# Separate tanh buffers, a band matrix built on VectorE, and a new order of the tail in a local-attention and mixture-of-experts layer

**Profiler page.** How to read it: one execution, slowest core, us unless ns; L and a number is a source line. 1 busy time by engine, 2 the same in 40 slices (tenths; PEclk the granted TensorE clock), 3 DMA queues, 4 the chain that set the end, 5 groups by cost and what they waited for, 6 DMA issues and landing times.

```text
span 3276.8 us, 32197 instructions; the slowest of 8 cores (3265.5 to 3276.8 us)
## 1 busy us (share of the span) xinstructions
PE 2635.4 (80%) x11826; PEld 1155.1 (35%) x11826; DVE 1168.3 (36%) x2370; ACT 548.8 (17%) x485; POOL 505.9 (15%) x551
## 2 busy tenths in 40 slices
PE   2666464664526899999999999769999999999995
PEld 1212121131112344444444444334444444444443
DVE  5444444444443422323323322342222322222225
ACT  2331613505221011111011110010100010010010
POOL 0000000000001122222222222112231222222220
PEclk9758577585657999999999999979999999999997
DMA  7000000000024667778769769647797696787763
GB/s 163 1 0 0 0 0 0 0 0 0 0 20 42 65 65 73 70 70 76 73 65 86 69 65 87 67 75 76 66 89 67 65 93 64 66 83 74 74 65 73
DMA packets 626200, 179.55 MB, mean 55 GB/s; under 512 B 618624, under 2 KB 619904, under 8 KB 626048
## 3 DMA queue, kind: packets, MB, share of 16 engines
q0 software_dynamic: 621488, 160.66, 52.3%
q1 hardware_dynamic: 4560, 16.84, 1.5%
HBM read 329.71 MB, written 8.39 MB: 103 GB/s over the span
## 4 chain that ended last, share of the span: by engine, by line
PE 73%; DVE 14%; ACT 6%; issue 3%; DMA 2%; DVEq 1%; ACTq 0%; SPq 0%; POOLq 0%
PE py L1006 20%; PE pg L916 12%; PE pu L932 11%; PE py L916 9%; PE py L932 9%; ACT argb L400 4%; PE psc L409 3%; DVE argb L393 3%; PE pB L488 2%; PE pq L325 2%; PE pq L344 2%; DMA wdb<-wd 1%; DVE DallA L475 1%; DVE bnb L157 1%; DVEq L62 1%
## 5 line engine op out<-in xcount | busy, mean ns | idle before, releaser
L1006 PE MATMUL py<-hpr,wdb 128*128 128x512 bf16 x3168 | 705.1, 384 | 54.1 <-DVE hpr L955 40.0
L1006 PEld LDWEIGHTS py<-hpr,wdb 128*128 128x128 bf16 x3168 | 310.5, 99 | 438.4 <-issue 83.7
L916 PE MATMUL pg<-xm_fm,wgb 128*128 128x512 bf16 x1728 | 395.6, 382 | 3.0 <-DVE cwb L864 3.0
L409 PE MATMUL psc<-argb,vspb 128*16 128x512 bf16 x512 | 226.9, 595 | 205.1 <-ACT argb L400 205.1
L932 PE MATMUL pu<-xm_fm,wub 128*128 128x512 bf16 x1728 | 390.6, 379 | 0.0
L902 POOL DMA_DIRECT2D wgb<-wg x176 | 156.2, 887 | 1517.0 <-DVE x L600 922.1
L916 PE MATMUL py<-xm_fm,wgb 128*128 128x512 bf16 x1440 | 325.5, 379 | 0.0
L932 PE MATMUL py<-xm_fm,wub 128*128 128x512 bf16 x1440 | 325.5, 379 | 0.0
L947 DVE TENSOR_TENSOR t1b<-sgb,pu 128x1024 bf16<-128x1024 bf16 x108 | 131.9, 1222 | 527.1 <-PE pu L932 527.1
L1024 DVE SCALAR_TENSOR_TENSOR yfm<-py,yfm 128x1024 f32<-128x1024 f32 x128 | 156.8, 1225 | 454.6 <-PE py L1006 444.5
L400 ACT ACTIVATE argb<-argb 128x2048 bf16<-128x2048 bf16 x128 | 242.8, 1908 | 421.6 <-DVE argb L393 405.2
(11 more groups left out here) (122 smaller groups left out, 1357.4 us busy)
## 6 DMA issues: line engine op xcount, KB each, us to landing
wgb<-wg POOLq DMA_DIRECT2D x176, 256.0 KB, 5.3
wub<-wu POOLq DMA_DIRECT2D x176, 256.0 KB, 5.4
wdb<-wd POOLq DMA_DIRECT2D x128, 352.0 KB, 6.7
x<-x SPq DMA_DIRECT2D x4, 2048.0 KB, 26.3
out<-osc SPq DMA_DIRECT2D x16, 512.0 KB, 2.6
wgb<-wgs POOLq DMA_DIRECT2D x22, 256.0 KB, 5.5
wub<-wus POOLq DMA_DIRECT2D x22, 256.0 KB, 5.7
wdb<-wds POOLq DMA_DIRECT2D x16, 352.0 KB, 6.5
```

Source lines behind the costliest of these rows:

```text
L409: e.matmul(psc[0:16, 0:512], vsp[:, c * KW * KW + k * KW: c * KW * KW + (k + 1) * KW], tanb[i][:, ci * 512:(ci + 1) * 512], start=first, s ...
L916: last = e.matmul(gb[:, gg * 512:(gg + 1) * 512], wgb[sl][:, c * 128:(c + 1) * 128], xm_fm[:, c * T + tof + gg * 512: c * T + tof + (gg + ...
L1006: last = e.matmul(pbank[pyn][:, gg * 512:(gg + 1) * 512], wdb[sl][:, ic * 128:(ic + 1) * 128], hpr[:, ic * TH + gg * 512: ic * TH + (gg + ...
```

**Old kernel.**

| | before |
|---|---|
| median of 3 runs | 3279.12 us (3277.14 to 3280.96) |
| the profiled execution's own time | 3300.05 us |
| span of the profile, slowest core | 3276.8 us |
| spans of the 8 cores | 3265.5 to 3276.8 us |
| TensorE matmul busy | 2635.4 us, 80% |
| VectorE busy | 1168.3 us, 36% |
| ScalarE busy | 548.8 us, 17% |
| chain that ended last | PE 73%, DVE 14%, ACT 6%, issue 3%, DMA 2% |

**Computes.**

```python
# attention over a window of 16 neighbours, then a mixture of 8 experts (2 chosen) and a shared one
def attn(inputs, w1, w2, v):                    # inputs is the layer norm of x
    x_pad = jnp.pad(inputs, ((0, 0), (pl, pr), (0, 0)))
    idx = jnp.arange(T)[:, None] + jnp.arange(16)[None, :]
    local_proj = (x_pad @ w2)[:, idx]
    q = inputs @ w1
    score = jnp.squeeze(jnp.tanh(local_proj + q[:, :, None, :]) @ v, -1)
    weight = jax.nn.softmax(score, axis=-1)
    return jnp.einsum('btk,btkh->bth', weight, x_pad[:, idx])
...
x = x + layernorm(attn(layernorm(x), w1, w2, v))
x = x + layernorm(moe(layernorm(x), w_router, wg, wu, wd, wg_s, wu_s, wd_s))
```

**Patch.** Three things are changed. The tanh writes to two buffers of its own, and the sum that fills a buffer waits only for the tanh that last read it. The band matrix of a block is built in SBUF by VectorE alone: a clear of 128 x 384, then for each of the 16 offsets a drain and one scaled identity added at a shifted place; the 16 matmuls, their PSUM bank, the copy out of it and the constant `iwb` go. The thunks of the tail come in another order: a block's band matrix and its transposes are emitted before the statistics of the block before it.

```diff
--- before.py
+++ after.py
@@ -113,7 +113,6 @@
 
         x2 = en(nc.sbuf_tensor("x2", [128, TT * H], F32))
         idf = en(nc.sbuf_tensor("idf", [128, 128], F32))
-        iwb = en(nc.sbuf_tensor("iwb", [128, 448], BF16))
         idb = en(nc.sbuf_tensor("idb", [128, 128], BF16))
         onesb = en(nc.sbuf_tensor("onesb", [128, 128], BF16))
         vsp = en(nc.sbuf_tensor("vspb", [128, HC * KW * KW], BF16))
@@ -138,8 +137,6 @@
         ev_x = ev_xq[-1]
         ev_id = P.add("sync", lambda e: e.dma_start(out=idf[:], in_=d_id),
                       inc="dc", inc_amt=16)
-        P.add("gpsimd", lambda e: e.dma_start(out=iwb[:], in_=d_iw),
-              inc="dgc", inc_amt=16)
         P.add("gpsimd", lambda e: e.dma_start(out=idb[:], in_=d_id),
               inc="dgc", inc_amt=16)
         P.add("gpsimd", lambda e: e.dma_start(out=onesb[:], in_=d_ones),
@@ -195,8 +192,7 @@
             pjw = aen(nc.sbuf_tensor("pjw", [128, HC * 768], BF16))
             GW = min(4, HC)
             argb = [aen(nc.sbuf_tensor(f"argb{i}", [128, GW * 512], BF16)) for i in range(2)]
-            tanb = argb
-            DallA = aen(nc.sbuf_tensor("DallA", [128, KW * 128], BF16))
+            tanb = [aen(nc.sbuf_tensor(f"tanb{i}", [128, GW * 512], BF16)) for i in range(2)]
             scf = aen(nc.sbuf_tensor("scf", [16, 512], F32))
             sct = aen(nc.sbuf_tensor("sct", [128, 64], F32))
             wts = aen(nc.sbuf_tensor("wts", [128, 4 * KW], F32))
@@ -249,7 +245,6 @@
             ev_s_sct = None
             ev_s_smx = None
             ev_s_bbuf = None
-            ev_dallA_free = None
             zscr_free = [None]
             ev_q = ev_pj = None
             ev_sctv = None
@@ -394,8 +389,7 @@
                                 argb[i][:, ci * 512:(ci + 1) * 512],
                                 pjw[:, c * 768 + 121 + k: c * 768 + 121 + k + 512],
                                 qw[:, c * 512:(c + 1) * 512], op=A.add),
-                                waits=[ev_q_sp, ev_pj_sp, argb_free[i],
-                                       tanb_free[i]],
+                                waits=[ev_q_sp, ev_pj_sp, argb_free[i]],
                                 inc="v" if ci == GW - 1 else None)
                         evth = P.add("scalar", lambda e, i=i: e.activation(
                             tanb[i][:], argb[i][:], AF.Tanh),
@@ -466,39 +460,22 @@
 
                 def t_ub(blk, ui):
                     def f():
-                        nonlocal ev_dallA_free
-
-                        def dbuild(e, blk=blk):
+                        def ub(e, blk=blk, ui=ui):
+                            e.memset(uwide[ui][:], 0.0)
                             last = None
                             for k in range(KW):
+                                off = k + 121
                                 wcol = wts[:, blk * KW + k: blk * KW + k + 1]
-                                last = e.tensor_scalar(
-                                    DallA[:, k * 128:(k + 1) * 128], idb[:],
-                                    wcol, None, op0=A.mult)
+                                e.drain()
+                                last = e.scalar_tensor_tensor(
+                                    uwide[ui][:, off: off + 128], idb[:], wcol,
+                                    uwide[ui][:, off: off + 128],
+                                    op0=A.mult, op1=A.add)
                             return last
-                        evd = P.add("vector", dbuild,
-                                    waits=[ev_wt, ev_idb, ev_dallA_free],
-                                    inc="v")
+                        state[f"ub{blk}"] = P.add(
+                            "vector", ub, waits=[ev_wt, ev_idb, uw_free[ui]],
+                            inc="v")
                         P.drain("vector")
-
-                        def ummA(e):
-                            last = None
-                            for k in range(KW):
-                                s0_ = 39 - k
-                                last = e.matmul(
-                                    pB[0][:, 0:384],
-                                    DallA[:, k * 128:(k + 1) * 128],
-                                    iwb[:, s0_: s0_ + 384],
-                                    start=(k == 0), stop=(k == KW - 1))
-                            return last
-                        evm = P.add("tensor", ummA,
-                                    waits=[evd, ev_iw, ev_pB_free[0]], inc="t")
-                        ev_dallA_free = evm
-                        ev = P.add("vector", lambda e, ui=ui: e.tensor_copy(
-                            uwide[ui][:], pB[0][:, 0:384]),
-                            waits=[evm, uw_free[ui]], inc="v")
-                        ev_pB_free[0] = ev
-                        state[f"ub{blk}"] = ev
                     return f
 
                 def t_band_tr(blk, tau, kaps, ui):
@@ -605,16 +582,23 @@
                         P.drain("vector")
                     return f
 
-                thunks = []
+                per = []
                 for blk in range(4):
                     tau = b0 + blk
                     kaps = [kp for kp in (tau - 1, tau, tau + 1) if 0 <= kp < TT]
                     ui = blk % 2
-                    thunks.append(t_ub(blk, ui))
-                    thunks.append(t_band_tr(blk, tau, kaps, ui))
-                    for ki, kp in enumerate(kaps):
-                        thunks.append(t_band(blk, ki, kp, tau, len(kaps), ui))
-                    thunks.append(t_stats(blk, tau))
+                    mm = [t_band(blk, ki, kp, tau, len(kaps), ui)
+                          for ki, kp in enumerate(kaps)]
+                    per.append((t_ub(blk, ui), t_band_tr(blk, tau, kaps, ui),
+                                mm, t_stats(blk, tau)))
+                thunks = [per[0][0], per[0][1], per[1][0]]
+                for blk in range(4):
+                    thunks.extend(per[blk][2])
+                    if blk + 1 < 4:
+                        thunks.append(per[blk + 1][1])
+                    if blk + 2 < 4:
+                        thunks.append(per[blk + 2][0])
+                    thunks.append(per[blk][3])
                 thunks.append(t_rstd())
                 for blk in range(4):
                     thunks.append(t_x2(blk, b0 + blk))
```

**Forecast.** Attention fills roughly the first 930 us; ScalarE was to pace the score loop, VectorE's own sum to limit the tail. Terms 27 + 55 + 40 + 25 = 147 us, shaded to 139, gave 3140 us, 8 in 10 between 3085 and 3195.

**Effect.** Faster: a run takes 3.5% less time than it did.

The changed kernel takes 3164.57 us in the median of 10 executions (lowest 3162.59), against 3280.75 us for the kernel before beside it; the ratio is 0.9646 (0.9634 to 0.9659), 116 us less. Some executions of either kernel were disturbed, at a lower clock on one die, up to 3591 us; ratios here are of undisturbed ones alone, and so are the times given for the experiments. The forecast was 3140 us, between 3085 and 3195.

The account below looks back on a forecast made before the run.

Parts of the forecast that it names:

- the broken ring: Score loop: tanh, four matmuls, add and next tanh take 5.61 us for two groups; a second buffer pair frees the add.
- The first two terms: Score loops: about 27 us over the first span's 32 groups, some 55 us over 24 groups in each later span.
- to stay serial: Three later spans: some eight groups gain nothing, because VectorE's residual add waits in order for ScalarE.
- the pace that was forecast: Score loop with separate tanh buffers: 1.95 to 2.0 us a group, ScalarE's 1.92 us setting the pace.
- the 82 that were forecast: Score loops: the gains of 27 us in the first span and 55 us in the three later ones, taken together.
- The terms for the build, 40 us: Window builds, 16 blocks: VectorE held 5.5 us a block instead of about 8, 2.5 us less each, 40 us in all.
- the freed TensorE with the new order, 25 us: Attention tail: TensorE loses 76 us of matmuls and statistics go behind the next block's build; 25 us allowed.
- The way to the other side: Projections: drained steps of 0.5 us or more starve them, TensorE's clock drops, about 3290 us; chance of slower 0.04.
- 65: Attention part outside the score loops: 40 us for the build plus 25 us for freed TensorE and new order.
- the main term: Score loops: separate tanh buffers let the add wait for the tanh alone, 27 us plus 55 us gained.

**Why the prediction was right, and where its terms were off.**

**The outcome's main cause is the broken ring in the score loop.** With tanh written in place, VectorE could refill a buffer only after the matmuls had read it, so tanh, four matmuls, sum and tanh went round one behind the other, 5.61 us for two groups. With separate tanh buffers alone, old build and old order kept, the kernel took 3168 to 3170 us of the 3279 before, and the four score stages fell from 434.8 to 337.4 us. With the build and the order changed but the tanh in place, it took 3267 us; with all three changes it takes 3164.6.

**The first two terms, 27 us for the score stage of the first span and 55 for those of the later three, named the right mechanism and were too small: 97.7 us came.** The groups of each later span that were to stay serial, put at eight, were eight to ten. The step that was off is the pace of the others, taken as 1.95 to 2.0 us a group because tanh, matmuls and hand-overs were still to close a ring over two groups. The loop settled at 1.80 us, because TensorE's clock came up with it. Before, TensorE idled 0.85 to 1.03 us between runs of four matmuls and was granted 0.52 of full speed, in substance the 1.2 GHz level. With the separate buffers the first groups still ran so, 4.0 us for two, which is the pace that was forecast; after eight matmuls in a row (3.57 us) and an idle gap of only 0.45 us the next ones sped up, four took 1.02 us at a granted clock of 1.00, and ScalarE alone set the pace. The Trainium skill (TensorE: Matmul & The Clock Gate, What's actually happening) says that the gate has these two states and that recent activity releases the throttle; the trace agrees, at 0.52 and 1.00. An estimate from these rows: 2.01 less 1.80 us, over the 32 groups of the first span and 22 to 24 in each later one, makes some 21 of the 97.7 us the clock's and leaves some 77 for the broken ring at the old clock, near the 82 that were forecast. Separate buffers at the low clock throughout were not run.

**The clock is a part of this, not the cause.** With two matmuls that nobody reads added to each group and the tanh still in place, the clock rose to 0.96 and the kernel took 3234 us: a turn of 4.77 us, 2.38 us a group, 45 us in all. The 110 us of the separate buffers alone came in no run with the tanh in place.

**The terms for the build, 40 us, and for the freed TensorE with the new order, 25 us, are the ones that failed: 3.8 and 4.5 us came.** These are parts of the attention stretch, the time from the first sum of the score loop to the first expert-weight load, 811.1 us before; the 3.8 us hold the new build and the freed TensorE together, beside separate buffers and with the old order, and the 4.5 us the new order on top. In the time of the whole kernel the 3.8 us do not show. As to the build, each step was put at 0.32 us from the 250 ns of one scaling. The fused multiply-add takes 353 ns, and with the drain ahead of it 16 of them take 6.77 us, 0.43 us from start to start. With its clear a block holds VectorE for 7.2 us, not 5.5; the old way, scalings, matmuls and copy, took 7.7 to 8.8 us. That leaves some 0.5 to 1.6 us a block and not 2.5.

**Two things ate the rest of these gains.** With the old build's 76 us of matmuls went some of TensorE's clock: with separate buffers and the old order in both, the windows stages were granted 0.84 to 0.86 with the old build and 0.79 to 0.81 with the new one, and the projections went from 393 and 379 to 416 and 421 ns a matmul. TensorE's idle time for the build grew as well, from 85.0 to 114.2 us; whether the missing matmuls or the longer waits lowered the clock was not separated. And the order put a block's statistics behind the 7.2 us build of the block after next, so TensorE waited 55 us for the PSUM banks of the band product; with the statistics ahead of that build, this wait fell to 16 us and the attention stretch by 6.4 us.

**The two parts do not add up.** Buffers alone take 107.3 us from the attention stretch, build and order alone 15.4, all three 115.7. With the buffers the score loop hands TensorE over at full clock, and the windows stages with the last tail get 12 us shorter with nothing in them changed. Most of that is one thing: the kernel issues 12 filler matmuls, whose results nobody reads, behind each score loop, and these fell from 20.6 to 11.0 us over the four loops. The prediction had nothing for this. With the tanh in place the new build and order shorten the same stages by as much, 377.1 to 364.8 us. All three changes make it 359.1, 18.1 us less. So the two gains overlap; why by just this much was not tried.

**The way to the other side did not happen, but part of its mechanism did.** It had drained steps of 0.5 us or more starve the projections, drop TensorE's clock there and double three spans of 40 us, to 3290 us. Steps of 0.43 us came near; the clock fell in the first windows stage from 0.81 to 0.76, not to half throughout, no stage doubled, and the score stages outweighed it.

The range held because two errors of opposite sign met. By stages, the score loop gave some 16 us more than its 82, and the rest 18 in place of 65, 47 us less. By changes it is starker: the buffers alone, put at 82 us, took 107 us off the attention stretch, and build and order, put at 65, added 8 to that. The mechanism of the main term was right; that the sum came within 25 us of the forecast is in part luck.

**What to carry to other kernels.**

An in-place operation between two engines ties the refill of a buffer to the last reader of the result: read one turn of the chain, and if it holds three engines in a row, the input and the output want buffers of their own; here that alone was worth 110 us. Work taken off an engine is worth what the next wait leaves of it, and a dependent chain of small VectorE steps costs the full length of each step and the drain, not the pace of independent ones. Look at TensorE's granted clock before a loop is sized: here 45 us could be had, with the ring unbroken, by keeping the engine busy, and where 76 us of matmuls went, the matmuls that stayed got slower.

**What the runs showed of the hardware that was not expected.**

- Adding matmuls that nobody reads made the kernel faster: 2 more to each group's 4 took it from 3279 to 3234 us, because the granted clock in the first score stage rose from 0.54 to 0.96 and four score matmuls took 1.02 in place of 1.87 us.
- Much the same idle gaps went with either level of the clock. With the tanh in place, runs of 1.87 us and gaps of 0.85 to 1.03 us stayed at a granted clock of 0.52 over 75 us; with separate buffers, once it had risen, runs of 1.02 us and gaps of 0.78 us stayed at 1.00 over 45 us.
- Sixteen scalings of 128x128 on VectorE, each recorded at 251 ns, take 2.69 us (0.16 us apart, overlapped); sixteen multiply-adds of 353 ns, each behind a drain, take 6.77 us (0.43 us apart).
- Tanh, recorded at 1.90 us, is 1.80 us from start to start when ScalarE is never idle.
- In the changed kernel eight projection matmuls took 1.89 us at a granted clock of 1.00; then TensorE waited 5.96 us for VectorE, which had a 7.2 us build ahead of its copy, and the next eight took 3.57 us at 0.50. The Trainium skill (TensorE: Matmul & The Clock Gate, Loop structure matters more than you think) says that VectorE's copy of a result out of PSUM does not break the warmth; here the copy came behind a build, and the clock fell.
